# Mixture-of-experts stage on one core: four experts get a fixed tile whose rows are picked by 0/1 products

## The edit

Each of the experts 0 to 3 gets one fixed tile: the first 128 rows that chose it. VectorE builds for it a 0/1 matrix (`goes_to`) that compares each token's place in the expert's region with the numbers 1 to 128, and TensorE multiplies the token rows by it, eight products of 128x128x128 in two halves (`gather`), which gives the tile already turned. The weights of its rows and their numbers are read from the table later, in one small DMA, and the weight is applied when the result is copied out. The table's list shrinks from 23 to 19 tiles. The filler from `places(1)` on goes. The order of the work at the end changes: the direct results come by halves and are added to the residual first, and GpSimd adds the two choices of the second half.

```diff
+FIXED = 4
+LISTED = DYN - FIXED
 # SyncE
-            for i in range(DYN):
+            for i in range(LISTED):
                 at = ahead[i] if i < PAIR else sp.value_load(xrow[0:1, i:i + 1], min_val=0, max_val=SROWS - P)
+                n = FIXED + i
+                sp.dma_start(xd[:, n, :], slots_d[bass.ds(at, P), :]).then_inc(s_xd[GROUP_OF[n]], 16)
+                if i == PAIR - 1:
+                    sp.dma_start(xd[:, 0:FIXED, 0:2], slots_d[0:FIXED * REGION].rearrange("(e r) c -> r e c", r=REGION)[0:P, :, 0:2])\
+                        .then_inc(s_fixed_ids, 16)
 # GpSimd, after the results' scatter
+            pool.wait_ge(s_yin[1], 32)
+            nc.gpsimd.tensor_tensor(yin[:, 0, at, :], yin[:, 0, at, :], yin[:, 1, at, :], ALU.add).then_inc(s_sum, 1)
 # ScalarE
             def result(n):
+                act.wait_ge(s_y, max(n + 1, FIXED))
+                if n < FIXED:
+                    act.wait_ge(s_fixed_ids, 16)
+                    nc.scalar.activation(ysb(n), ps[:, Y_BANK, y_cols(n)], ACT.Copy, scale=xd[:, n, 1:2]).then_inc(s_yout, 1)
 # VectorE
+            mask_kv(1)
             statistics2(0)
-            mask_kv(1)
+            def goes(n, hf):
+                at = tiles_of(hf)
...
+                nc.vector.tensor_tensor(goes_to[n][:, at, :], slot_no[:, :].unsqueeze(1).to_broadcast([P, TH, P]),
+                                        first_slot[:, at, n:n + 1].to_broadcast([P, TH, P]), ALU.is_equal).then_inc(s_goes[n], 1)
             count_half()
+            first_slots(0)
             statistics2(1)
+            goes(0, 0)
+            goes(1, 0)
             ranks(1)
...
             places(1)
+            first_slots(1)
             row_weights(1)
+            goes(0, 1)
+            pad_places()
+            goes(1, 1)
+            goes(2, 0)
+            goes(2, 1)
+            group_low(0)
             tile_list()
-            for e in range(E - LAST_LOW, E):
-                low(e)
-            pair_low(0)
-            pair_low(1)
+            group_low(1)
             hidden(0)
+            goes(3, 0)
+            goes(3, 1)
+            group_low(2)
             hidden(1)
+            low(E - 2)
+            group_low(3)
+            hidden(2)
+            low(E - 1)
+            hidden(3)
...
             for hf in range(NH):
-                dve.wait_ge(s_yin[hf], 32)
-                nc.vector.tensor_tensor(yin[:, 0, at, :], yin[:, 0, at, :], yin[:, 1, at, :], ALU.add).then_inc(s_sum, 1)
-                dve.wait_ge(s_sum, hf + 1)
-                nc.vector.tensor_tensor(yin[:, 0, at, :], yin[:, 0, at, :], t2[:, at, :], ALU.add).then_inc(s_added, 1)
+                dve.wait_ge(s_direct, hf + 1)
+                nc.vector.tensor_tensor(t2[:, at, :], t2[:, at, :],
+                                        ps[:, X_BANK[hf], :].rearrange("p (t c) -> p t c", c=C), ALU.add).then_inc(s_added, 1)
+            dve.wait_ge(s_yin[0], 32)
+            nc.vector.tensor_tensor(yin[:, 0, at, :], yin[:, 0, at, :], yin[:, 1, at, :], ALU.add).then_inc(s_half_sum, 1)
             for hf in range(NH):
...
+                nc.vector.tensor_tensor(yin[:, 0, at, :], yin[:, 0, at, :], t2[:, at, :], ALU.add).then_inc(s_done, 1)
 # TensorE
+            def gather(n, hf):
+                if hf == 0:
+                    x_bank_free(n)
+                pe.wait_ge(s_tn, NT + TH * (hf + 1))
+                pe.wait_ge(s_goes[n], hf + 1)
+                for t in range(hf * TH, (hf + 1) * TH):
+                    last = mm(ps[:, X_BANK[n % 2], 0:P], xr[:, 0, t, 2:ROW], goes_to[n][:, t, :], t == 0, t == NT - 1)
             logits(1)
-            keep_warm(4)
+            gather(0, 0)
             places(1)
             counts()
-            for k in range(WARM_FROM, CHOICES * NT + 1):
-                pe.wait_ge(s_issued, k)
-                keep_warm(2)
-            keep_warm(4)
-            pe.wait_ge(s_scat, 16 * CHOICES * NT)
-            keep_warm(9)
-            pe.wait_ge(s_list, 2)
+            gather(0, 1)
+            gather(1, 0)
+            gather(1, 1)
             pe.wait_ge(s_wlo, E - LAST_LOW)
-            pe.wait_ge(s_last_low, LAST_LOW)
-            pair_turn(0)
             first(0)
-            pair_turn(1)
+            gather(2, 0)
+            gather(2, 1)
             first(1)
             turn(0)
-            for n in range(DYN):
+            gather(3, 0)
+            gather(3, 1)
+            first(2)
+            turn(1)
+            second(0)
+            first(3)
+            turn(2)
+            second(1)
+            turn(3)
+            second(2)
+            pe.wait_ge(s_list, 2)
+            pe.wait_ge(s_last_low, LAST_LOW)
+            group_turn(FIXED)
+            second(3)
+            first(FIXED)
+            group_turn(FIXED + 1)
+            first(FIXED + 1)
+            turn(FIXED)
+            for n in range(FIXED, DYN):
...
-                if n > STORED:
-                    direct(n - 1)
-            direct(DYN - 1)
+            for hf in range(NH):
+                for n in range(STORED, DYN):
+                    direct(n, hf)
```

More of the change, by code:

```diff
@@ L47 @@
 WARM = 3
-WARM_FROM = 7
 CHOICES = 2
 DYN = CHOICES * NT + E - 1
+FIXED = 4
+LISTED = DYN - FIXED
 PAIR = 2
-PAIRS = (DYN + PAIR - 1) // PAIR
+GROUPS = tuple((n, n + 1) for n in range(FIXED)) + \
+    tuple((n, min(n + PAIR, DYN)) for n in range(FIXED, DYN, PAIR))
+GROUP_OF = {n: g for g, (first, end) in enumerate(GROUPS) for n in range(first, end)}
 XRING = 3
@@ L73 @@
 R_FILL = R_SLOT + E
-R_CUM = R_FILL + NT
+R_SKIP = R_FILL + E * NT
+R_CUM = R_SKIP + E
 R_TILE = R_CUM + E * E
-R_ROW = R_TILE + DYN
-R_END = R_ROW + DYN
+R_ROW = R_TILE + LISTED
+R_END = R_ROW + LISTED
 def experts_half(experts, half):
@@ L167, in build @@
         skip = sb("skip", [1, E])
[L168 to L173, removed]
+        fin = sb("fin", [1, LISTED, E])
+        skipped = sb("skipped", [1, LISTED, E])
+        finished = sb("finished", [1, LISTED])
+        rowf = sb("rowf", [1, LISTED])
+        woff = sb("woff", [1, LISTED], I32)
+        xrow = sb("xrow", [1, LISTED], I32)
         prow = sb("prow", [1, E], I32)
@@ L178, in build @@
         token_f = sb("token_f", [P, DIRECT])
+        slot_no = sb("slot_no", [P, P])
+        first_slot = sb("first_slot", [P, NT, FIXED])
         t2 = sb("t2", [P, NT, C])
@@ L264, in build @@
         s_scat, s_ysc = sem("rows_scattered"), sem("results_scattered")
-        s_xd = [sem(f"pair_loaded_{g}") for g in range(PAIRS)]
+        s_xd = [sem(f"group_loaded_{g}") for g in range(len(GROUPS))]
+        s_fixed_ids, s_slot_no, s_first_slot = (sem(n) for n in ("fixed_tile_ids_loaded", "slot_numbers_set", "first_slots_ready"))
+        s_goes = [sem(f"fixed_tile_{n}_chosen") for n in range(FIXED)]
         s_xt, s_ghi, s_glo = (sem(n) for n in ("pair_transposed", "pair_hi_ready", "pair_lo_ready"))
@@ L302, in build @@
         ROUTE = SUM_BANK
-        COUNT_BANK, GATE_BANK = X_BANK[0], 4
+        COUNT_BANK, GATE_BANK = H3[1], 4
         CONV_BANK, TURN_BANK = (0, 1, 6, 7), (2, 3, 4, 5)
@@ L309, in build, with group, y_cols @@
         GATHER = ((0, 0), (0, 1), (1, 0), (1, 1))
-        def pair_of(i):
-            return slice(i * PAIR, min((i + 1) * PAIR, DYN))
+        def group(g):
+            first, end = GROUPS[g]
+            return range(first, end), (end - first) * P
+        def y_cols(n):
+            return slice(n % FIXED * C, (n % FIXED + 1) * C)
         block = ctx.enter_context(nc.Block())
@@ L372, in _ @@
             nc.gpsimd.memset(ones_m[:, :], 1.0).then_inc(s_onesm, 1)
+            nc.gpsimd.iota(slot_no[:, :], [[1, P]], base=1, channel_multiplier=0, allow_small_or_imprecise_dtypes=True)\
+                .then_inc(s_slot_no, 1)
             def low(e):
@@ L567, in result, with group_high @@
             def result(n):
[L568 to L573, removed]
+                act.wait_ge(s_y, max(n + 1, FIXED))
+                if n < FIXED:
+                    act.wait_ge(s_fixed_ids, 16)
+                    nc.scalar.activation(ysb(n), ps[:, Y_BANK, y_cols(n)], ACT.Copy, scale=xd[:, n, 1:2]).then_inc(s_yout, 1)
+                else:
+                    nc.scalar.copy(ysb(n), ps[:, Y_BANK, y_cols(n)]).then_inc(s_yout, 1)
+            def group_high(g):
+                cols_x = group(g)[1]
                 act.wait_ge(s_xt, g + 1)
                 if g >= XRING:
-                    act.wait_ge(s_h3, (g - XRING + 1) * PAIR)
-                nc.scalar.copy(xg_hi[:, g % XRING, 0:n], ps[:, X_BANK[g % 2], 0:n]).then_inc(s_ghi, 1)
+                    act.wait_ge(s_h3, GROUPS[g - XRING][1])
+                nc.scalar.copy(xg_hi[:, g % XRING, 0:cols_x], ps[:, X_BANK[g % 2], 0:cols_x]).then_inc(s_ghi, 1)
             def tanh(hf):
@@ L589, in _ @@
             tanh(1)
-            pair_high(0)
+            group_high(0)
+            group_high(1)
             silu(0)
-            pair_high(1)
+            group_high(2)
             silu(1)
             turned(0)
```

(169 more changed lines are left out.)

21 lines of the change are left out of this document (12 added, 9 removed).

## The program it belongs to

```python
gate_logits = xf @ gate_w.T                       # 1024 x 8
weights, indices = jax.lax.top_k(gate_logits, 2)
weights = jax.nn.softmax(weights, axis=-1)
combine = zeros.at[jnp.arange(N)[:, None], indices].add(weights)
for e in range(8):
    h = jax.nn.silu(xf @ w1[e].T) * (xf @ w3[e].T)   # 128 -> 384
    out = out + combine[:, e:e + 1] * (h @ w2[e].T)  # 384 -> 128
t = t + out
```

## Where the time went without the edit

| | before |
|---|---|
| time, median of 3 runs | 181.28 us (179.77 to 184.03) |
| profiled execution's own time | 180.55 us |
| its span | 178.8 us |
| mean granted TensorE clock | 0.944 |
| TensorE busy (matmul) | 160.4 us (90%) |
| VectorE busy | 99.9 us (56%) |
| ScalarE busy | 65.0 us (36%) |
| GpSimd busy | 64.6 us (36%) |
| TensorE's share of the chain that ended last | 56% |
| VectorE's share of it | 26% |

### Its profile

The page is one execution under the profiler, slowest core; times in us unless marked ns, Lnnn a source line. Parts: engine busy times, 40 slices in busy tenths (PEclk is TensorE's granted clock), DMA queues, the critical chain, the costliest instruction groups (busy, mean ns, idle before and its releaser), DMA issues.

```text
span 178.8 us, 4479 instructions
## 1 busy us (share of the span) xinstructions
PE 160.4 (90%) x1712; PEld 128.9 (72%) x1712; DVE 99.9 (56%) x216; ACT 65.0 (36%) x138; POOL 64.6 (36%) x64
## 2 busy tenths in 40 slices
PE   6879799999899999969699989789999999999840
PEld 4336356667588976858587757679999999999740
DVE  0499999999753967769368500033333333347044
ACT  4072028060352242553201000046666666665200
POOL 8500007500599310020587771002444444444200
PEclk9999999999999999995558799999999999999996
DMA  5999700000520000000011331223331000001153
GB/s 158 297 421 421 215 4 4 4 4 4 178 61 5 0 0 5 0 0 0 30 33 65 111 93 48 66 64 79 89 93 52 29 29 33 29 29 37 72 191 117
DMA packets 11673, 14.16 MB, mean 79 GB/s; under 512 B 1970, under 2 KB 9780, under 8 KB 11396
## 3 DMA queue, kind: packets, MB, share of 16 engines
q1 hardware_dynamic: 9892, 10.45, 18.2%
q0 software_dynamic: 1184, 2.44, 3.8%
q10 hardware_dynamic: 576, 0.98, 1.7%
HBM read 8.85 MB, written 5.01 MB: 78 GB/s over the span
## 4 chain that ended last, share of the span: by engine, by line
PE 56%; DVE 26%; DMA 5%; POOL 5%; issue 4%; ACT 2%; DVEq 0%; POOLq 0%
PE ps L926 46%; DVE dacc L730 18%; POOL slots_d L417 5%; PE ps L1212 4%; PE ps L937 4%; DMA wqkv_sb<-w_qkv_d 2%; DMA att<-y_d 2%; PE ps L1242 1%; PE ps L1016 1%; DVE att L913 1%; DVE qpad L623 1%; ACT t L501 1%; DMA slots_d<-xr,pos 1%; DVE bn L649 0%; DVE dacc L718 0%
## 5 line engine op out<-in xcount | busy, mean ns | idle before, releaser
L730 DVE SCALAR_TENSOR_TENSOR dacc<-qpad,dwq_sb,dacc 128x1120 f32<-128x1120 f32 x24 | 34.2, 1426 | 0.8
L426 POOL DMA_INDIRECT y_d<-ysb_at,kv_all x21 | 20.1, 957 | 38.6 <-ACT ysb_at L569 38.6
L926 PE MATMUL ps<-img,cw 32*32 32x512 f32 x800 | 28.5, 608 | 2.0 <-issue 1.0
L926 PE MATMUL ps<-yc 128*128 128x256 f32 x80 | 24.6, 461 | 2.1 <-DVE yc L611 1.2
L926 PEld LDWEIGHTS ps<-img,cw 32*32 32x32 f32 x800 | 16.5, 103 | 12.3 <-issue 7.1
L875 DVE TENSOR_TENSOR xg_lo<-ps,xg_hi 128x256 fp32r<-128x256 f32 (+1 forms) x12 | 5.0, 414 | 36.4 <-ACT xg_hi L577 36.4
L926 PEld LDWEIGHTS ps<-yc 128*128 128x128 f32 x80 | 17.4, 229 | 7.6 <-DMA slots_d<-xr,pos 3.8
L417 POOL DMA_INDIRECT slots_d<-xr,pos x16 | 16.3, 1016 | 12.0 <-DVE xr L824 7.8
L926 PE MATMUL ps<-exp_sb,q 128*128 x138 | 19.4, 276 | 0.6 <-ACT ysb_at L569 0.6
L926 PE MATMUL ps<-whi,xg_hi 128*128 x46 | 17.5, 379 | 1.2 <-DVE xg_lo L875 1.0
L853 DVE SCALAR_TENSOR_TENSOR att0T<-ps,kv_all,att0T 128x384 f32<-128x384 f32 x23 | 14.0, 612 | 7.8 <-ACT att0T L559 7.8
(11 more groups left out here) (164 smaller groups left out, 239.4 us busy)
## 6 DMA issues: line engine op xcount, KB each, us to landing
exp_sb<-experts_d SPq DMA_DIRECT2D x2, 2304.0 KB, 11.8
kv_all<-slots_d SPq DMA_DIRECT2D x23, 65.0 KB, 1.8
y_d<-yc SPq DMA_DIRECT2D x1, 1024.0 KB, 4.6
slots_d<-pads SPq DMA_DIRECT2D x8, 65.0 KB, 1.9
att<-y_d SPq DMA_DIRECT2D x2, 256.0 KB, 3.6
att<-y_d ACTq DMA_DIRECT2D x2, 256.0 KB, 4.4
out_d<-att SPq DMA_DIRECT2D x2, 256.0 KB, 2.1
slots_d<-pads SPq DMA_DIRECT2D x1, 455.0 KB, 15.8
```

Of the source, the lines that this page charges most:

```text
L426: nc.gpsimd.indirect_dma_start(y_d, bass.IndirectOffsetOnAxis(xd[:, i, 0:1].bitcast(I32), 0), ysb(i), None).then_inc(s_ysc, 16)
L730: nc.vector.scalar_tensor_tensor(sums, window, tap, sums, ALU.mult, ALU.add).then_inc(s_dwt, 1)
L926: return nc.tensor.matmul(dst, lhsT, rhs, start=start, stop=stop, skip_group_check=onto_sum)
```

## A guess before measuring

The prediction took the rows' journey, then TensorE, as the bound: 8.6 (listed tiles) + 1.5 (earlier start) + 1.3 (closing sums) = 11.4 us off 181.3, about 170, with half a microsecond for small delays 170.5 us, range 166.5 to 175.5.

## Measured

Run time went down by 6.3%.

The changed kernel takes 169.75 us (median of 4, 167.75 to 173.81) against 180.74 us for the kernel before beside it: a ratio of 0.937, 95% interval 0.925 to 0.950. Some executions of either kernel are slower by a per cent or two, and the ratios compare the fast ones alone, so they are not quite the quotients of the medians.

What follows compares the result with a forecast made beforehand.

Steps and rivals of the forecast that it cites:

- The listed tiles, 8.6 us less: Series of listed tiles on TensorE: 19 tiles instead of 23, four at about 2.15 us each, 8.6 us off the path.
- The first listed product at 114.6 us, 1.5 us earlier: Start of the listed tiles on TensorE: first product near 114.6 us instead of 116.1, another 1.5 us gained.
- Picking and tiles: TensorE while rows travel: four fixed tiles cost 8.6 us, picking their rows 7.3 us of the path.
- The 1.5 us allowed for stalls on VectorE: Before the listed tiles: eight added comparisons, with tile list and low parts queued behind them, stall work by 1.5 us.
- The clock: TensorE before the listed tiles: a clock that averaged 0.87 and starts low adds about 1 us.
- The rows have landed by then, so their journey no longer decides.: Start of the listed tiles, near 114.6 us: rows are already there, so their journey no longer sets it.
- the earlier start: First listed product on TensorE: near 114.6 us instead of 116.1, counted as 1.5 us gained.
- The closing sums, 1.3 us less: Kernel's end: five additions in a row behind the results' load become about three, one on GpSimd, 1.3 us less.
- The rival: TensorE during the rows' journey: half speed throughout, listed tiles near 129 us, kernel about 184 us; slower by over 2%: 0.03.
- The large term: Series of listed tiles on TensorE: four tiles fewer, 8.6 us off the path.

## Review

### Why the prediction was right, and which of its terms were off

The main cause of the gain is that four of 23 tiles left the series behind the rows' journey and run on TensorE during it, in place of filler. The series, from the turn of the first pair read from the table to the issue of the results' load, fell from 53.36 to 45.13 us, 8.23 us of the 10.5 us by which the span fell. With the changed kernel made to run these four tiles only after the rows had landed, the first listed pair was turned 10.9 us later and the kernel took 179.45 us, 0.988 of the kernel before instead of 0.937.

Point by point:

- **The listed tiles, 8.6 us less (four at 2.15 us).** Right within 0.4 us: 8.23. A tile still takes 0.33 us of transposes and 1.72 of products. New in the series is a wait of 0.60 us for the second pair's load.
- **The first listed product at 114.6 us, 1.5 us earlier.** It came at 114.33 (before: 116.10), but by luck, for the sum of TensorE's work behind it was wrong in its parts. Picking and tiles were counted at 15.9 us; where they ran at full clock, after the rows had landed, they took 13.95 us (109.86 to 123.81). The 1.5 us allowed for stalls on VectorE did not come: TensorE was busy 13.00 of 13.00 us from 95 to 108. The clock cost about 2.0 us, not 1: from the picking at 95.78 to the first fixed tile's products at 100.43 it took 4.65 us, and 2.60 us (109.86 to 112.46) where the clock was full. So TensorE was done at 111.96 us. Two things that the sum left out filled the gap: 0.95 us of waiting for the first pair's load, and 1.42 us from the turn of that pair to its first product.
- **"The rows have landed by then, so their journey no longer decides."** This step failed. The last scatter landed at 109.52 us, but the loads that read the rows back were then still to come, the first issued at 110.16, and TensorE stood 0.95 us for the first pair's load and 0.60 for the second's. With six of every eight picking products left out, it stood 4.20 us instead, the turn came 2.72 us after the loads' issue as against 2.75, and the kernel took 172.97 us, not less than the 169.75 of the changed one. The journey sets the start. What the lower clock and the picking cost was covered by it, with 0.95 us to spare.
- **Why the series starts earlier.** The prediction put the earlier start down to TensorE being done sooner with the four tiles than with its filler. It was to be had without the tiles: the kernel before ran nine filler products after the rows had landed and turned its first pair at 114.71 us; with three it turned it at 112.69, its span 2.1 us shorter (timed ratio 0.992, 0.983 to 0.9998). The changed kernel, at 112.91, gained about as much, and it too no longer runs that filler.
- **The front, not in the prediction.** The change also masks the second half's key-value product before it takes the statistics of the first half's sum. The run with the tiles held back has this order too, and its convolution ended when that of the kernel before did: its first scatter started at 85.06 us instead of 86.10. The changed kernel's own profile shows 0.73 us (85.37). None of that reached the first load, issued at 110.16 after and 110.04 before: from the first scatter's start to the last one's it took 21.86 us instead of 21.02, because VectorE's comparisons held scatters up. With the comparisons for three of the four tiles left out it was 20.55 us.
- **The closing sums, 1.3 us less.** Mis-sized: 0.47 us. The new order of these sums, put alone into the kernel before, gave 0.4 us in the trace and a ratio of 0.999 (0.993 to 1.005). Counting the additions in a row was wrong, for the second half's load lands 5.4 us after its issue, and its addition on GpSimd takes 1.57 us where VectorE takes 0.69.
- **The rival: stalls on VectorE keep TensorE at half speed for the whole stretch, and the kernel takes 184 us.** The granted clock did stay at 0.50 from 81 to 98 us and averaged 0.60 to 100.4, but it was full from there to 108, and TensorE had no stall on VectorE.

The terms add up to 11.4 us less, where the span fell by 10.5: the series gave 0.4 us less than forecast, the earlier start 0.3 more (1.80 us) and the closing sums 0.8 less. The timed median fell by 11.0 us, to 169.75 against the 170.5 of the prediction. The large term was right in size and cause. That the total came so close is in part luck, as the start was right in size alone.

### What to carry to other kernels

Filler that keeps TensorE's clock up marks a place where real work may cost nothing, as long as it fits: look there for work whose inputs are already on the chip, even if getting at them takes extra products. Here about 16 us of it, at partly lower clock, ended 0.95 us before it would have been in the way. Before counting what else such a change saves, find which wait ends last at the end of the stretch; here it was the journey and the first pair's load behind it, so that taking three quarters of the picking away moved the start not at all, and about 1 us more work would have used up the slack. And give a filler no more products than the wait it covers, as its surplus is on the path: six products too many had put the first pair 2.0 us later.

### What the runs showed of the hardware

**VectorE's long two-input operations hold up GpSimd's scatters.** A scatter that begins while VectorE compares or subtracts two large SBUF operands ends 0.83 to 0.84 us after that work, instead of taking its usual 0.96 us. In the changed kernel these are two comparisons from 96.57 to 97.84 us with the scatter of 97.00 to 98.68, and a subtraction of 105.15 to 106.10 with the scatter of 105.39 to 106.93; in the kernel before two subtractions and the scatter of 100.24 to 101.76:

```profile
99.11 1.81 DVE L881 TENSOR_TENSOR wlo<-exp_sb,whi 128x768 fp32r<-128x768 f32 x2
100.24 1.52 POOL L417 DMA_INDIRECT slots_d<-xr,pos  x1 [0.30 <-issue]
```

Where two operations follow each other it is not always the second that counts: in the changed kernel the scatter of 102.77 us began during the first of two comparisons (102.31 to 102.99) and ended at 103.83, 0.84 us behind that one. Scatters that begin ahead of the operation keep their 0.96 us. With the comparisons for three of the four tiles left out, the three long scatters near them (1.14, 1.68 and 1.06 us) took 0.95 to 0.96 us. The Trainium skill, SBUF — State Buffer, "Who interferes with whom", says that a VectorE instruction with two SBUF inputs contends with a GpSimd instruction that reads SBUF, and that issue order decides which of them blocks. The traces agree, if issuing an indirect DMA counts as such a reader, which no run here shows by itself. The same section also tells of a probe in which `tensor_tensor` did not stall a DMA; the indirect DMAs here were held up by it, by 0.10 to 0.72 us each in the changed kernel.

**TensorE busy at the low clock.** In the changed kernel it was busy 7.00 of 7.00 us from 88 to 95 us, at a granted clock of 0.50, the lower of its two levels (1.2 GHz), with small routing products and 128-column picking products, and the clock was still 0.50 from 95 to 98 us:

```profile
95.00:98.00 3.00, 3.00 (x14) 3.00 (x15) 2.59 (x6) 0.13 (x1) 2.39 (x3) 0.50 0.19 57
98.00:100.40 2.40, 2.40 (x16) 2.40 (x14) 1.99 (x10) 0.13 (x1) 1.79 (x3) 0.60 0.31 86
```

In the kernel before, which ran four 256-column filler products from 90.11 us, the clock was 0.87 from 95 to 98 us; it was 0.50 again from 98 to 100 us, with TensorE busy 2.00 of 2.00 us, and full from 101 us. In the changed kernel it was full from about 100.4. The Trainium skill, TensorE: Matmul & The Clock Gate, Part 1, says that "the default state is throttled, and activity releases the throttle"; the traces agree in so far as the clock rose, in both, while TensorE was at work.

**A slow load.** One of the second listed pair's loads took 2.78 us from issue to landing where 1.9 is this kernel's median. With the comparisons for three tiles left out, TensorE did not wait for this pair's load. Whether the small transfer of the fixed tiles' numbers, put just ahead of it, is to blame was not tried.
